# Wide attention: both heads of a pair in one step of pass one, with their low parts in the two halves of the contraction rows

## The chip, the cores and the metric

The kernel runs on one core of a Trainium2 chip. The metric is the device time of one execution in microseconds (us). Before the change three runs gave a median of 1946.57 us (1944.33 to 1949.03).

## What is computed

The program is a small two-layer model on x of 4 x 512 tokens x 128 channels: in layer 0 a wide grouped attention, a gated feed-forward, a narrow differential attention and the feed-forward again; in layer 1 a linear attention, a mixture of experts, a masked narrow attention and the experts again. The change touches the wide attention alone, which is, on the normalised x:

```
Q = (X @ Wq).reshape(n, s, 4, 4, 64)      # 4 groups of 4 heads, 64 wide
K = (X @ Wk).reshape(n, s, 4, 64)
V = (X @ Wv).reshape(n, s, 4, 64)
raw = einsum('bsgwe,btge->bstgw', Q, K / 8)
attn = softmax(raw, axis=t)
A = einsum('bstgw,btge->bsgwe', attn, V).reshape(n, s, 1024)
out = X + A @ Wpost
```

## The kernel before

The wide attention (`a_pe`, `a_act`, `a_dve`, `a_pool`, `a_sp`) works on NGA = 16 groups, one for each batch (4) and key group (4): four heads of 64 channels, 512 queries, 512 keys. A group has UNITS = 16 units. Unit u is one head and one block of 128 tokens: `unit(u)` gives the pair p of heads (0 for u < 8), the block i, and the head, of which j = u % 2 is the one within the pair. So units 2i and 2i+1 are the two heads of a pair on one block.

Each fp32 product is made of bf16 parts. A query is split into a high part and a low rest, a key likewise. `ka` holds in its 128 rows the high part of the keys in one half and their low part in the other; `st_a` holds the queries' high part twice, in both halves. One matmul of `st_a` with `ka` gives high x high plus high x low. `st_b` holds in rows 0 to 63 the queries' low part, and `kc[:, 0]` the keys' high part, for the second matmul. Rows 64 and 65 of `st_b` hold the negated row maxima in two parts, which pass two adds to the scores through rows of ones in `kc[:, 1]`; pass one meets zeros there in `kc[:, 0]`.

There are two passes. Pass one (`pass1`, L415 to L429) makes a unit's scores, queries in partitions, in one of two PSUM banks `score[u % 2]`: L427 is the matmul of the high parts (128 rows), L428 that of the lows (66 rows). VectorE takes the row maximum of it (`row_max`, L635 to L638), and `a_max` counts these. Pass two (L487 and L488) makes the transposed scores less their maximum in `tscore[u % 2]`; ScalarE takes the exponential (L597), GpSimd splits off its low part (L786), and `values` (L449, L455) multiplies with V and sums, once for four units, in matmuls of 32 columns, 32 matmuls a call.

TensorE's order is written out by hand in the loop at L475 to L500: first pass one of all units of group 0 and of the first LEAD_A = 8 of group 1 (here called the opening), then for every unit n: pass one of unit n + 24, pass two of unit n, and at set units `values` (u = 1, 5, 9, 13), the queries' projections of group g + 2 (L398, u = 2 and 6), the keys' (L393, u = 0 of even g), V's (L404, u = 12) and the output's (L412, u = 15). In pass one unit n waits for `a_max` to reach n - 1, which is the maximum of unit n - 2, the one that last filled its bank:

```
n = UNITS * g + u
if n >= 2:
    pe.wait_ge(sem("a_max"), n - 1)
```

VectorE's order (`a_dve`) follows the same loop: one `row_max` of unit n + 24 for each u, and behind it the other work of that u. This is `low_q` (L672, the low part of one head's queries of group g + 2) at u = 5, 6, 9, 10 for heads 0 to 3; `low_k` (L659) at u = 2 and 4 and `copy_k` (L665) at u = 3 and 12 of even g; `recip` (L686, L687) at u = 6; `negate` (L647, L648) at u = 7; `turn` (L653) at u = 8; `norm` (L695) at u = 11 and 13; `add` (L679) at u = 0. An engine carries out its own instructions in order; a wait holds back all that is behind it.

Of the kernel before, what the change touches and what calls it, by code (L numbers as in the profile page):

```python
# [27 lines left out]
HH = 4  # L28
D8 = 8
DA = 64  # L30
# [3 lines left out]
UNITS = HH * TPC  # L34
LEAD_A = 8
# [8 lines left out]
ALU = mybir.AluOpType  # L44
# [31 lines left out]
def build(nc, wide_w, x_in, wts, cst, vec, moe_w, stack_n, out):  # L76
    wofs, wn = offsets(W_COLS)
    kofs, kn = offsets(K_COLS)
    with ExitStack() as ctx:
# [5 lines left out]
        def sem(name):  # L85
            if name not in sems:
                sems[name] = ctx.enter_context(nc.semaphore(name))
            return sems[name]
# [53 lines left out]
        def ch(t, c):  # L142
            return t[:, c * T:(c + 1) * T]
# [14 lines left out]
        def bf_view(at, n):  # L158
            return arena[:, at:at + n // 2].bitcast(BF16)

        st_a = [bf_view(1024 * i, 2048).rearrange("p (h t) -> p h t", h=HH) for i in range(3)]
        st_b = [bf_view(3072 + 1024 * i, 2048).rearrange("p (h t) -> p h t", h=HH) for i in range(3)]
# [12 lines left out]
        pb = [pflat[:, 0:N], pflat[:, N:2 * N]]  # L175


        kc = [bf_view(6144 + 512 * i, 1024).rearrange("p (h t) -> p h t", h=2) for i in range(4)]
        ka = [bf_view(8192 + 256 * i, 512) for i in range(4)]
        p_low = [bf_view(9216 + 256 * i, 512) for i in range(P_SLOTS)]  # L180
# [16 lines left out]
        score = [ps[:, i, :] for i in range(2)]  # L197
# [139 lines left out]
        NGA = 16  # L337
# [3 lines left out]
        AT_K, AT_Q, AT_V, AT_PROJECT = 0, (2, 6), 12, 15  # L341
        NORM_AT, RECIP_U, NEGATE_U = (11, 13), 6, UNITS - 1 - LEAD_A

        def unit(u):

            p, i, j = u // PAIRS, u % PAIRS // 2, u % 2
            return p, i, 2 * p + j
# [28 lines left out]
        def a_pe(pe):  # L376
            def take(*job):
                bank, n, before = spare[job]
                if before and before[0] == "k":
                    pe.wait_ge(sem("a_klo"), before[1] + 2)  # L380
                if before and before[0] == "q":
                    pe.wait_ge(sem("a_qlo"), HH * before[1] + 2 * before[2] + 2)
                if before and before[0] == "v":
                    pe.wait_ge(sem("a_vwide"), 2 * before[1] + before[2] + 1)
                if before and before[0] == "project":
                    pe.wait_ge(sem("a_add"), before[1] + 1)
                return spare_bank[bank], sem(f"a_job{bank}")

            def project_k(g):

                bank, done = take("k", g, 0)
                at = (g % HH) * DA
                nc.tensor.matmul(bank, wide_k[:, at:at + P], ch(xn, g // HH), start=True, stop=True).then_inc(done, 1)  # L393

            def project_q(g, p):

                bank, done = take("q", g, p)
                nc.tensor.matmul(bank, wide_q[g % HH][:, p * P:(p + 1) * P], ch(xn, g // HH), start=True, stop=True).then_inc(done, 1)  # L398
# [15 lines left out]
                last.then_inc(done, 1)  # L414

            def pass1(g, u):
                m, (p, i, h) = g % 3, unit(u)
                q = slice(i * P, (i + 1) * P)
                if u == 0:
                    pe.wait_ge(sem("a_kset"), g + 1)  # L420
                if i == 0:
                    pe.wait_ge(sem("a_qlo"), HH * g + h + 1)
                    pe.wait_ge(sem("a_qcopy"), HH * g + h + 1)
                n = UNITS * g + u
                if n >= 2:
                    pe.wait_ge(sem("a_max"), n - 1)
                nc.tensor.matmul(score[u % 2], st_a[m][:, h, q], ka[g % 4], start=True, stop=False)  # L427
                nc.tensor.matmul(score[u % 2], st_b[m][0:DA + 2, h, q], kc[g % 4][0:DA + 2, 0, :], start=False,  # L428
                                 stop=True).then_inc(sem("a_s"), 1)  # L429

            def values(k):

# [32 lines left out]
            for p in range(2):  # L465
                project_q(0, p)
            pe.wait_ge(sem("a_zero"), 1)
            for u in range(UNITS):
                pass1(0, u)
                if u in (3, 7):  # L470
                    project_q(1, (u - 3) // 4)
            for u in range(LEAD_A):
                pass1(1, u)
            for g in range(NGA):
                m = g % 3  # L475
                for u in range(UNITS):
                    p, i, h = unit(u)
                    n = UNITS * g + u
                    ahead = n + UNITS + LEAD_A
                    if ahead < UNITS * NGA:  # L480
                        pass1(ahead // UNITS, ahead % UNITS)
                    if u == 0:
                        pe.wait_ge(sem("a_shput"), 16 * (g + 1))
                    if n >= 2:
                        pe.wait_ge(sem("a_exp"), n - 1)
                    q = slice(i * P, (i + 1) * P)
                    nc.tensor.matmul(tscore[u % 2], ka[g % 4][:, q], st_a[m][:, h, :], start=True, stop=False)  # L487
                    nc.tensor.matmul(tscore[u % 2], kc[g % 4][0:DA + 2, 1, q], st_b[m][0:DA + 2, h, :],  # L488
                                     start=False, stop=True).then_inc(sem("a_t"), 1)
                    if n >= 5 and n % 4 == 1:  # L490
                        values((n - 5) // 4)
                    if g + 2 < NGA:
                        if u == AT_K and g % 2 == 0:
                            project_k(g + 2)
                        if u in AT_Q:
                            project_q(g + 2, AT_Q.index(u))
                    if u == AT_V and v_half(g):
                        project_v(*v_half(g))
                    if u == AT_PROJECT and g >= 1:
                        project_out(g - 1)  # L500
# [118 lines left out]
            att_b.proj_act(act, att_b.jobs()[:att_b.first])  # L619

        def zero_dve(dve):
            for m in range(3):
                nc.vector.memset(st_b[m][DA:DA + 2, :, :], 0.0)
            for m in range(4):
                nc.vector.memset(kc[m][DA:DA + 2, 0, :], 0.0)
                last = nc.vector.memset(kc[m][DA:DA + 2, 1, :], 1.0)
            last.then_inc(sem("a_zero"), 1)

        def a_dve(dve):
# [32 lines left out]
            def copy_k(g):  # L662
                dve.wait_ge(sem("a_khi"), g + 1)
                r = slice(DA * (g % 2), DA * (g % 2) + DA)
                nc.vector.tensor_copy(kc[g % 4][0:DA, :, :], ka[g % 4][r].unsqueeze(1).broadcast_to([DA, 2, T])) \  # L665
                    .then_inc(sem("a_kset"), 1)

            def low_q(g, h):
                bank = job("q", g, h // 2)
                dve.wait_ge(sem("a_qhi"), HH * g + h + 1)  # L670
                r = slice(DA * (h % 2), DA * (h % 2) + DA)
                nc.vector.tensor_tensor(st_b[g % 3][0:DA, h, :], bank[r], st_a[g % 3][r, h, :], ALU.subtract) \  # L672
                    .then_inc(sem("a_qlo"), 1)

            def add(g):
                bank = job("project", g, 0)
# [25 lines left out]
            for h in range(HH):  # L702
                low_q(0, h)
# [10 lines left out]
            for g in range(NGA):  # L714
                for u in range(UNITS):
                    ahead = UNITS * (g + 1) + u + LEAD_A
# [1494 lines left out]
```

## Time and profile before

| | |
|---|---|
| median of 3 runs | 1946.57 us |
| the profiled execution, its own time | 1943.88 us |
| its span in the profile | 1942.1 us |
| mean granted TensorE clock, as a share of 2.4 GHz | 0.946 |
| TensorE busy (matmuls) | 1720.9 us, 89% |
| VectorE busy | 1237.4 us, 64% |
| ScalarE busy | 1041.7 us, 54% |
| GpSimd busy | 742.0 us, 38% |
| opening of the wide attention, first L427 to the first L487 | 34.06 to 59.87 us |
| its main loop | from 59.87 to about 487 us |

"Busy" counts matmuls with overlapping, modelled ends, so it isn't the share of a peak. The engines are PE (TensorE, with PEld for its weight loads), DVE (VectorE), ACT (ScalarE), POOL (GpSimd) and SP (SyncE, which issues DMAs). In a row of the timeline a number in brackets is the idle time of the engine just before, with what released it; where the next row begins before the one above has ended, the matmuls overlap in the pipeline, and start to start is what one costs.

### The profile page before, as it was taken

The page shows a single profiled execution, that of the slowest core. Times are in us where ns is not written, and L with a number is a line of the kernel's source. Part 1 is how long each engine was busy: PE and PEld are TensorE (multiplying, and loading weights), DVE is VectorE, ACT ScalarE, POOL GpSimd, SP SyncE. Part 2 cuts the span into 40 slices and gives each one's busy share as a digit, 9 for nine tenths or more (in the row PEclk, how much of TensorE's full clock was granted, in tenths as well). Part 3 has the DMA queues.
Part 4 walks back from the last instruction along what each step waited for, and adds up shares of the span by engine and source line. Part 5 has one row for each costly group of instructions (what it writes and reads, how often), then busy time and mean ns, then how long its engine had stood idle before and what let it go on. Part 6 is the DMA issues. An engine that isn't in the chain of part 4 may idle for free.

```text
span 1942.1 us, 29731 instructions
## 1 busy us (share of the span) xinstructions
PE 1720.9 (89%) x10914; PEld 669.1 (34%) x10914; DVE 1237.4 (64%) x1613; ACT 1041.7 (54%) x1462; POOL 742.0 (38%) x879
## 2 busy tenths in 40 slices
PE   5999999998668899999768869999969997799998
PEld 2343434433222222222224334444422222344443
DVE  4677766772478788888348245555568891455554
ACT  5456655664547677778666523333437775232332
POOL 1577777778131111111003035555520110355554
PEclk9899999999879999999889979999979998799999
DMA  5011100110143311211000011111113110101111
GB/s 229 2 24 24 25 13 24 24 25 24 36 141 108 114 56 52 63 50 42 13 1 1 0 32 30 38 32 37 56 55 113 55 56 14 34 33 32 32 32 32
DMA packets 74506, 87.77 MB, mean 45 GB/s; under 512 B 27432, under 2 KB 50352, under 8 KB 74128
## 3 DMA queue, kind: packets, MB, share of 16 engines
q1 hardware_dynamic: 74384, 86.13, 14.4%
q8 instruction: 78, 1.28, 0.3%
q14 instruction: 44, 0.36, 0.1%
HBM read 64.34 MB, written 21.11 MB: 44 GB/s over the span
## 4 chain that ended last, share of the span: by engine, by line
PE 38%; issue 20%; POOL 17%; DVE 10%; ACT 5%; SPq 4%; DMA 4%; POOLq 1%; DVEq 0%; ACTq 0%
POOL arena L2013 13%; PE ps L449 5%; DVE mx_n L1275 4%; PE ps L1168 3%; PE ps L427 3%; DMA rsum_n<-sq 2%; PE ps L428 2%; PE ps L1152 2%; PE ps L1140 2%; PE ps L487 2%; PE ps L488 2%; PE ps L244 2%; PE ps L1183 2%; PE ps L455 1%; POOL std L1345 1%
## 5 line engine op out<-in xcount | busy, mean ns | idle before, releaser
L1275 DVE TENSOR_REDUCE mx_n<-ps 128x2 f32<-128x1024 f32 x384 | 453.2, 1212 | 55.3 <-PE ps L1140 52.8
L2013 POOL TENSOR_TENSOR arena<-pbuf 128x512 bf16<-128x512 f32 x256 | 290.5, 1136 | 274.8 <-DVE pbuf L1957 274.6
L1899 ACT ACTIVATE pbuf<-ps 128x512 f32<-128x512 f32 x256 | 152.7, 597 | 379.4 <-PE ps L1824 379.4
L786 POOL TENSOR_TENSOR arena<-pbuf 128x512 bf16<-128x512 f32 x256 | 266.3, 1053 | 135.6 <-ACT pbuf L597 135.6
L1957 DVE TENSOR_TENSOR pbuf<-pbuf,ps 128x512 f32<-128x512 f32 x256 | 175.1, 684 | 211.6 <-PE ps L1824 168.6
L1262 ACT ACTIVATE pbuf<-ps 128x1024 f32<-128x1024 f32 x258 | 263.0, 1025 | 81.1 <-PE ps L1152 71.1
L1824 PE MATMUL ps<-arena,moe 128*128 128x512 bf16 (+1 forms) x768 | 292.3, 381 | 0.0
L597 ACT ACTIVATE pbuf<-ps 128x512 f32<-128x512 f32 x256 | 151.8, 597 | 183.6 <-PE ps L488 182.3
L638 DVE TENSOR_REDUCE mx<-ps 128x1 f32<-128x512 f32 x256 | 174.0, 685 | 113.0 <-PE ps L428 111.3
L1140 PE MATMUL ps<-arena 50*128 50x512 bf16 x768 | 154.5, 398 | 21.8 <-DMA arena<-n_k 10.0
L1168 PE MATMUL ps<-pbuf,arena 128*32 128x256 f32 x2064 | 167.7, 398 | 4.3 <-ACT sq L1236 4.1
L1152 PE MATMUL ps<-arena 58*128 58x512 bf16 x768 | 151.8, 392 | 15.1 <-DVE mx_n L1275 14.0
L1262 ACT ACTIVATE arena<-ps 128x1024 f32<-128x1024 f32 x126 | 128.6, 1025 | 41.6 <-PE ps L1152 36.7
L1373 POOL TENSOR_SCALAR shift_n<-mx_n 128x16 bf16<-128x16 f32 x48 | 12.7, 265 | 346.6 <-DVE mx_n L1275 346.6
L1822 PE MATMUL ps<-std,moe 128*128 128x512 bf16 x256 | 100.2, 391 | 15.4 <-DVE arena L1935 15.4
L427 PE MATMUL ps<-arena 128*128 128x512 bf16 x256 | 101.0, 394 | 10.3 <-DVE mx L638 8.6
L1824 PEld LDWEIGHTS ps<-arena,moe 128*128 128x128 bf16 x768 | 75.1, 98 | 101.1 <-issue 3.0
L1822 PE MATMUL ps<-xn,moe 128*128 (+1 forms) x256 | 100.4, 392 | 4.2 <-DVE pbuf L1957 4.2
L1822 PE MATMUL ps<-pbuf,moe 128*128 128x512 bf16 x256 | 99.5, 389 | 4.3 <-POOL arena L2013 4.3
L428 PE MATMUL ps<-arena 66*128 66x512 bf16 x256 | 100.8, 394 | 0.0
L1823 PE MATMUL ps<-xn,moe 128*128 (+1 forms) x256 | 100.4, 392 | 0.0
L1823 PE MATMUL ps<-std,moe 128*128 128x512 bf16 x256 | 100.0, 391 | 0.0
(256 smaller groups left out, 2649.7 us busy)
## 6 DMA issues: line engine op xcount, KB each, us to landing
arena<-e_w SPq DMA_DIRECT2D x64, 256.0 KB, 3.1
arena<-n_q SPq DMA_DIRECT2D x96, 96.0 KB
arena<-n_k SPq DMA_DIRECT2D x96, 96.0 KB
std<-a_rec SPq DMA_DIRECT2D x32, 256.0 KB, 3.9
moe<-moe_w SPq DMA_DIRECT2D x1, 6144.0 KB, 23.9
std<-n_rec SPq DMA_DIRECT2D x24, 256.0 KB
n_q<-arena SPq DMA_DIRECT2D x8, 384.0 KB, 2.9
n_k<-arena SPq DMA_DIRECT2D x8, 384.0 KB, 3.1
```

Of the source, the lines that this page charges most:

```text
L638: nc.vector.reduce_max(mx[:, i * HH + h:i * HH + h + 1], score[n % 2], AX.X).then_inc(sem("a_max"), 1)
L786: nc.gpsimd.tensor_tensor(p_low[n % P_SLOTS], p_all[n % P_SLOTS], parts(p_all[n % P_SLOTS])[:, :, 1], ALU.subtract).then_inc(sem("a_rest"), 1)
L1140: last = nc.tensor.matmul(bank[:, j, :], qs[m][r, p, i * P:(i + 1) * P], ks[m][r, p, :], start=True, stop=True)
L1152: last = nc.tensor.matmul(bank[:, j, :], ks[m][r, p, i * P:(i + 1) * P], qs[m][r, p, :], start=True, stop=True)
L1168: last = nc.tensor.matmul(n_o[32 * h:32 * h + 32, q], vn[g % 4][:, i, h, :], self.weights(g, i)[:, h, q], start=(i == 0 and g % 2 == 0 and ...
L1262: nc.scalar.activation(self.weights(g, i)[:, 2 * p:2 * p + 2, :], self.slot("a", n), ACT.Exp, scale=D8 ** -0.5) \
L1275: nc.vector.reduce_max(mx_n[:, g % 2, at:at + 2], self.slot("d", n), AX.X).then_inc(self.s("max"), 1)
L1822: nc.tensor.matmul(bank, expert(kind, e, f, 1), hi, start=start, stop=False)
L1823: nc.tensor.matmul(bank, expert(kind, e, f, 0), hi, start=False, stop=False)
L1824: return nc.tensor.matmul(bank, expert(kind, e, f, 1), lo, start=False, stop=stop)
L1957: nc.vector.tensor_tensor(hid[n % 4], gate_sb[n % 4], u_bank[n % 2], ALU.mult) \
L2013: nc.gpsimd.tensor_tensor(hid_rest[n % 4], hid[n % 4], parts(hid[n % 4])[:, :, 1], ALU.subtract) \
```

## The change

Pass one takes two units in one call. It waits for both banks to be free, then issues the two high products (128 rows), then the two low products: the even head's in rows 0 to 63 and the odd head's in rows 64 to 127. For that the odd heads' queries' lows are written twice by `low_q`, into rows 0 to 63 (where pass two reads them) and into rows 64 to 127, and `copy_k` copies the keys' high part into rows 64 to 127 of `kc[:, 0]` too. `low_at` counts the new number of `low_q`'s instructions. The zeroing of rows 64 and 65 falls away.

```diff
+        def low_at(g, h):
+
+            return 6 * g + (1, 2, 4, 5)[h] + h % 2
...
             def pass1(g, u):
-                m, (p, i, h) = g % 3, unit(u)
+
+                m, (p, i, first) = g % 3, unit(u)
                 q = slice(i * P, (i + 1) * P)
                 if u == 0:
-                    pe.wait_ge(sem("a_kset"), g + 1)
+                    pe.wait_ge(sem("a_kset"), 2 * g + 2)
                 if i == 0:
-                    pe.wait_ge(sem("a_qlo"), HH * g + h + 1)
-                    pe.wait_ge(sem("a_qcopy"), HH * g + h + 1)
+                    pe.wait_ge(sem("a_qlo"), low_at(g, first + 1))
+                    pe.wait_ge(sem("a_qcopy"), HH * g + first + 2)
                 n = UNITS * g + u
                 if n >= 2:
-                    pe.wait_ge(sem("a_max"), n - 1)
-                nc.tensor.matmul(score[u % 2], st_a[m][:, h, q], ka[g % 4], start=True, stop=False)
-                nc.tensor.matmul(score[u % 2], st_b[m][0:DA + 2, h, q], kc[g % 4][0:DA + 2, 0, :], start=False,
-                                 stop=True).then_inc(sem("a_s"), 1)
+                    pe.wait_ge(sem("a_max"), n)
+                for j in range(2):
+                    nc.tensor.matmul(score[j], st_a[m][:, first + j, q], ka[g % 4], start=True, stop=False)
+                for j in range(2):
+                    r = slice(DA * j, DA * j + DA)
+                    nc.tensor.matmul(score[j], st_b[m][r, first + j, q], kc[g % 4][r, 0, :], start=False, stop=True) \
+                        .then_inc(sem("a_s"), 1)
...
-            for u in range(UNITS):
+            for u in range(0, UNITS, 2):
                 pass1(0, u)
-                if u in (3, 7):
-                    project_q(1, (u - 3) // 4)
-            for u in range(LEAD_A):
+                if u in (2, 6):
+                    project_q(1, (u - 2) // 4)
+            for u in range(0, LEAD_A, 2):
                 pass1(1, u)
...
-                    if ahead < UNITS * NGA:
+                    if ahead < UNITS * NGA and u % 2 == 0:
                         pass1(ahead // UNITS, ahead % UNITS)
...
             def copy_k(g):
                 dve.wait_ge(sem("a_khi"), g + 1)
                 r = slice(DA * (g % 2), DA * (g % 2) + DA)
+                nc.vector.tensor_copy(kc[g % 4][DA:2 * DA, 0, :], ka[g % 4][r]).then_inc(sem("a_kset"), 1)
                 nc.vector.tensor_copy(kc[g % 4][0:DA, :, :], ka[g % 4][r].unsqueeze(1).broadcast_to([DA, 2, T])) \
                     .then_inc(sem("a_kset"), 1)
...
-                nc.vector.tensor_tensor(st_b[g % 3][0:DA, h, :], bank[r], st_a[g % 3][r, h, :], ALU.subtract) \
-                    .then_inc(sem("a_qlo"), 1)
+                for half in range(1 + h % 2):
+                    nc.vector.tensor_tensor(st_b[g % 3][DA * half:DA * half + DA, h, :], bank[r], st_a[g % 3][r, h, :],
+                                            ALU.subtract).then_inc(sem("a_qlo"), 1)
```

How the instructions stand on TensorE in the main loop, in group 0 from unit 10 up to pass one of unit 12. L427 and L428 are pass one's high and low matmul, L487 and L488 pass two's. Before:

```order
L427 MATMUL ps<-arena 128x512 [waits a_max]
L428 MATMUL ps<-arena 128x512
L487 MATMUL ps<-arena 128x512 [waits a_exp]
L488 MATMUL ps<-arena 128x512
L427 MATMUL ps<-arena 128x512 [waits a_max]
L428 MATMUL ps<-arena 128x512
L487 MATMUL ps<-arena 128x512 [waits a_exp]
L488 MATMUL ps<-arena 128x512
```

And in the changed kernel, where L434 are the two high matmuls, L437 the two low ones, L496 and L497 pass two's:

```order
L434 MATMUL ps<-arena 128x512 [waits a_max]
L434 MATMUL ps<-arena 128x512
L437 MATMUL ps<-arena 128x512 x2
L496 MATMUL ps<-arena 128x512 [waits a_exp]
L497 MATMUL ps<-arena 128x512
L496 MATMUL ps<-arena 128x512 [waits a_exp]
L497 MATMUL ps<-arena 128x512
```

One wait for `a_max` stands where two stood, ahead of both units' matmuls, and pass two of the two units now follows without pass one between them.

VectorE in group 1 from `low_q` at u = 5 to the second part of `negate` at u = 7. L638 is the row maximum, L672 `low_q`, L686 and L687 `recip`, L647 and L648 `negate`. Before:

```order
L672 TENSOR_TENSOR arena<-ps,arena 64x512 [waits a_qhi,a_job0]
L638 TENSOR_REDUCE mx<-ps 128x1 [waits a_s]
L672 TENSOR_TENSOR arena<-ps,arena 64x512 [waits a_qhi,a_job0]
L686 TENSOR_TENSOR rsum<-rsum_parts 128x16 [waits a_gath]
L687 RECIPROCAL rsum<-rsum 128x16 [waits dve_chain]
L638 TENSOR_REDUCE mx<-ps 128x1 [waits a_s]
L647 TENSOR_SCALAR shift_n<-mx 128x16 [waits a_turned,a_max]
L648 SCALAR_TENSOR_TENSOR shift_n<-mx,shift_n 128x16 [waits dve_chain]
```

And in the changed kernel, where L644 is the row maximum, L680 `low_q`, L694 and L695 `recip`, L653 and L654 `negate`:

```order
L680 TENSOR_TENSOR arena<-ps,arena 64x512 [waits a_qhi,a_job0]
L644 TENSOR_REDUCE mx<-ps 128x1 [waits a_s]
L680 TENSOR_TENSOR arena<-ps,arena 64x512 [waits a_qhi,a_job0]
L680 TENSOR_TENSOR arena<-ps,arena 64x512
L694 TENSOR_TENSOR rsum<-rsum_parts 128x16 [waits a_gath]
L695 RECIPROCAL rsum<-rsum 128x16 [waits dve_chain]
L644 TENSOR_REDUCE mx<-ps 128x1 [waits a_s]
L653 TENSOR_SCALAR shift_n<-mx 128x16 [waits a_turned,a_max]
L654 SCALAR_TENSOR_TENSOR shift_n<-mx,shift_n 128x16 [waits dve_chain]
```

Between the maxima of units 6 and 7 there were three instructions and are now four; the second `low_q` of an odd head is the new one.

## Rows read from the trace of the kernel before

**Rows 1.** Windows: busy time of each engine (instructions), TensorE's granted clock, DMA share, GB/s.
```profile
60.00:450.00 390.00, 381.43 (x2897) 158.67 (x2895) 274.18 (x424) 234.95 (x419) 287.74 (x315) 1.00 0.08 20
```

**Rows 2.** Timeline of PE, group 5, units 6 to 12: start us, us, instruction, idle before.
```profile
204.43 0.39 PE L427 MATMUL ps<-arena 128*128 128x512 bf16 x1
...
205.31 1.02 PE L398 MATMUL ps<-xn,arena 128*128 128x512 f32 x2
...
207.04 0.38 PE L427 MATMUL ps<-arena 128*128 128x512 bf16 x1
...
208.41 0.38 PE L427 MATMUL ps<-arena 128*128 128x512 bf16 x1 [0.33 <-DVE mx L638]
...
211.28 0.39 PE L427 MATMUL ps<-arena 128*128 128x512 bf16 x1
...
213.04 0.38 PE L427 MATMUL ps<-arena 128*128 128x512 bf16 x1
```

**Rows 3.** Timeline of DVE over the same units, and one row four groups later.
```profile
205.07 0.69 DVE L638 TENSOR_REDUCE mx<-ps 128x1 f32<-128x512 f32 x1 [1.79 <-PE ps L428]
205.79 0.69 DVE L672 TENSOR_TENSOR arena<-ps,arena 64x512 bf16<-64x512 f32 x1
206.51 0.74 DVE L686 TENSOR_TENSOR rsum<-rsum_parts 128x16 f32<-128x16 f32 x1
...
207.57 0.69 DVE L638 TENSOR_REDUCE mx<-ps 128x1 f32<-128x512 f32 x1
...
211.92 0.69 DVE L638 TENSOR_REDUCE mx<-ps 128x1 f32<-128x512 f32 x1 [0.48 <-PE ps L428]
...
213.37 0.69 DVE L638 TENSOR_REDUCE mx<-ps 128x1 f32<-128x512 f32 x1
...
315.56 0.73 DVE L686 TENSOR_TENSOR rsum<-rsum_parts 128x16 f32<-128x16 f32 x1
```

**Rows 4.** Waits from 60 to 450 us: us in total, times, longest.
```profile
PEld ps L449 <- POOL arena L786: 12.4, 23, 0.7
```

**Rows 5.** Timeline of PE in the narrow attention: 50-row matmuls between 128-row ones.
```profile
561.03 1.02 PE L936 MATMUL ps<-xn,wsb 128*128 128x512 f32 x2
561.99 0.39 PE L1140 MATMUL ps<-arena 50*128 50x512 bf16 x2
562.31 1.13 PE L936 MATMUL ps<-xn,wsb 128*128 128x512 f32 x2
```

**Rows 6.** Timeline of PE in the opening: first L427, unit 2's, and unit 24's.
```profile
34.06 0.38 PE L427 MATMUL ps<-arena 128*128 128x512 bf16 x1 [0.24 <-DVE arena L672]
...
37.76 0.39 PE L427 MATMUL ps<-arena 128*128 128x512 bf16 x1 [2.57 <-DVE mx L638]
...
59.06 0.58 PE L427 MATMUL ps<-arena 128*128 128x512 bf16 x1
```

**Rows 7.** The instructions of L665, copy_k: duration ns min/median/max.
```profile
L665 DVE COPY arena<-arena x16: 407/436/1018, 32.7 to 407.7; 64x1024 bf16<-64x1024 bf16 x16
```

**Rows 8.** Timeline of PE: three gaps of the narrow attentions.
```profile
641.71 0.39 PE L1152 MATMUL ps<-arena 58*128 58x512 bf16 x2 [2.04 <-DVE mx_n L1275]
...
666.10 0.39 PE L1152 MATMUL ps<-arena 58*128 58x512 bf16 x2 [1.60 <-DVE mx_n L1275]
...
868.57 0.70 PE L1183 MATMUL ps<-std,wsb 128*128 128x256 f32 x2 [1.95 <-POOL std L1345]
```

**Rows 9.** Windows around gaps of PE; the clock is the third number from the end.
```profile
34.00:44.00 10.00, 6.66 (x22) 1.90 (x22) 8.42 (x14) 5.99 (x11) 0.00 (x0) 1.00 0.00 0
44.00:60.00 16.00, 13.97 (x33) 2.60 (x34) 12.89 (x22) 1.61 (x3) 0.00 (x0) 0.58 0.01 3
640.00:652.00 12.00, 8.47 (x76) 2.53 (x76) 9.44 (x10) 6.14 (x6) 2.10 (x5) 1.00 0.39 122
668.00:671.40 3.40, 3.40 (x25) 0.59 (x24) 2.75 (x3) 1.71 (x2) 0.18 (x1) 0.51 0.34 110
869.30:872.70 3.40, 3.40 (x24) 0.55 (x22) 1.70 (x2) 1.92 (x2) 0.00 (x0) 0.50 0.14 46
```

More of the change, by code:

```diff
@@ L381, in take @@
                 if before and before[0] == "q":
-                    pe.wait_ge(sem("a_qlo"), HH * before[1] + 2 * before[2] + 2)
+                    pe.wait_ge(sem("a_qlo"), low_at(before[1], 2 * before[2] + 1))
                 if before and before[0] == "v":
@@ L621, in zero_dve @@
         def zero_dve(dve):
-            for m in range(3):
-                nc.vector.memset(st_b[m][DA:DA + 2, :, :], 0.0)
             for m in range(4):
-                nc.vector.memset(kc[m][DA:DA + 2, 0, :], 0.0)
                 last = nc.vector.memset(kc[m][DA:DA + 2, 1, :], 1.0)
```

## The prediction

> **What bounds the kernel now.** I read first the windows, for the stage that the change touches. From 60 to 450 us TensorE is busy 381 of 390 us at a granted clock of 1.00, while VectorE has 274, ScalarE 235 and GpSimd 288 us [rows 1]. So TensorE sets the pace, and what it waits for adds to the time. Then I read TensorE's timeline over half a group. From unit 10's pass one to unit 12's there are eight matmuls of 512 columns in 211.28 to 213.04, 0.22 us each start to start; from unit 6's to unit 8's there are eight and one fp32 projection in 2.61 us, so the projection costs 0.86 [rows 2]. From unit 8's to unit 9's it takes 1.37 where four matmuls need 0.87: 0.50 us of waiting, for a row maximum. VectorE's timeline tells why. Between the maxima of units 6 and 7 stand one `low_q` (0.72 start to start) and `recip` (1.06, from 206.51 to 207.57), so the maximum of unit 7 ends only at 208.26, and TensorE's next matmul starts 0.15 later, at 208.41 [rows 2, 3]. A group takes (315.56 - 206.51) / 4 = 27.26 us [rows 3]. The kernel lives from the two score banks: TensorE fills one while VectorE reads the other.
>
> **The change: what TensorE saves.** Each pair of units needs two high products and two low ones. If the two lows run side by side, one slot of 0.22 us goes, 128 times: 27.8 us. The nearest rows say that they do: in the narrow attention two 50-row matmuls, in rows 0 and 64, are followed by the next 128-row one after 0.32 us (561.99 to 562.31), not after 0.44 [rows 5]. But 0.32 is not 0.22 either: leaving the form costs 0.10, and entering it too, since the second of the two L936 starts at 561.46, is through 0.43 later at 561.89, and the next starts at 561.99 [rows 5]. All neighbours of the two lows are 128-row matmuls, so a pair costs 0.22 + 0.32 + 0.32 = 0.85 us (unrounded) for 0.87. The sum takes 0.03 us a pair: 116 pairs of the main loop, -3 us. The bounds are -28 (no cost of the switch) and +14 (0.22 more a pair, lows not side by side).
> The Trainium skill, TensorEngine Tiling (Array Packing), section Theoretical Speedup, promises up to 2x where the contraction is at most 64, which is the 27.8 us; its Key Properties say that a change of the tiling mode drains the engine. The two 0.10 us agree with the second.
>
> **What it makes TensorE wait.** Before, unit n waited for the maximum of n - 2. Now a pair waits for both maxima of the pair before, and VectorE can't begin on these until the whole pair is through. Filling and reading take turns. TensorE's path from one pair's first matmul to the next pair's is the pair (0.85), four of pass two (0.87) and what else stands there. VectorE's path is: 0.95 until the first maximum begins (0.64 now, from 204.43 to 205.07 [rows 2, 3], and 0.31 since the lows start behind two highs and a switch), 0.72 for that maximum, what stands between the two, 0.69 for the second, 0.15 to TensorE: 2.51 us plus what stands between. What stands behind the second hides under the next pair. The longer path counts:
> - Units 6 and 7: between the maxima `low_q` of head 1, now twice (1.44), and `recip` (1.06): 5.01 us. TensorE's own path is 2.61 - 0.03 = 2.58. **It waits 2.43 us** at unit 8. From the trace directly: unit 6's pass one to the end of unit 7's maximum is 3.83 us now (204.43 to 208.26), and 0.31 + 0.72 + 0.15 come on top.
> - Units 10 and 11: `low_q` of head 3 twice (1.44): 3.95 us. TensorE's own path is 1.76 - 0.03 = 1.73. **It waits 2.22 us** at unit 12. Here 211.28 to 213.37 + 0.69 is 2.78 now [rows 2, 3].
> - Units 2 and 3 in even groups: `low_k` (as long as `low_q`): 3.23 against 2.58, so 0.65 us.
> - Elsewhere TensorE's path is longer. Units 0, 4, 8 and 12 have `values` in it (over 3.5 us), unit 14 the output's projection (two of 0.86, so 3.4), and between their maxima stands at most one instruction of 0.7.
>
> `low_q` runs for groups 2 to 15, in the loop's first 14 groups; `recip` is missing in the first. So: 13 x 2.43 + 1 x 1.37 + 14 x 2.22 + 7 x 0.65 = 68.6 us. What goes: the 0.50 at unit 9, 14 times (7.0), and the waits ahead of unit 13 and of its `values`, since the new wait at unit 12 gives the other engines time; I take a third of the 12.4 us that `values`' loads wait for GpSimd [rows 4], 4 us. With the 3 us saved, the main loop gains **+55 us**. GpSimd (288 of 390 us) and ScalarE have more room in a longer group, so I cost them at nothing. VectorE's new instructions come to 32 x 0.7 + 16 x about 0.3 (`copy_k`'s second copy has half the elements of one whose median is 0.44 [rows 7]) = 27 us; what isn't counted above lies behind a second maximum and is covered by the next pair.
>
> **The opening.** There is no pass two to fill TensorE, so each of its 12 pairs takes VectorE's path. Now it goes from 34.06 to 59.06 [rows 6]. Then: the first pair waits for three `low_q` and the second copy, 34.06 + 1.44 + 0.3 = 35.8. Twelve turns of 2.51 are 30.1. Between maxima or ahead of them come three more `low_q` of group 0 (1.1 uncovered), `copy_k` (0.75) and two doubled `low_q` (2.9): 70.6, or +11.5. TensorE's clock falls in this stretch already (0.58 from 44 to 60 [rows 9]); at half of it a pair's 0.95 becomes 1.62, for some seven pairs: 4.7 more. **+16 us**, between 11 and 18.
>
> **The clock in the main loop.** It is 1.00 now. New gaps of 2.0 to 2.3 us (a wait less the pipeline's overlap) may change that, and no row of this stage shows it. The nearest are idle gaps of TensorE elsewhere. After 2.57 us in the opening the clock stayed at 1.00 up to 44 us, and it did around the one of 2.04 us [rows 6, 8, 9]; after 1.60 and 1.95 us it was at half, 0.51 and 0.50, for about 3.4 us soon after [rows 8, 9]. Two of four; as the loop runs densely again behind a gap, I take four in ten: 11 of the 27 large waits, each with 3.4 us at half clock, in which 1.7 us of work are lost: **+19 us**. The bounds are 0 and, with a fall at each and some lasting twice as long, 27 x 2.6 = +70.
>
> **The sum.** 55 + 16 + 19 = +90 us. The profiled execution took 1943.9 us, which becomes 2034; it lies 2.7 below the median of the runs, so I forecast **2037 us** (+4.6%). The stages behind shift as a whole and are costed at nothing.
>
> **The rivals.**
> - *The same waits, no fall of the clock.* For it: 2.57 us of idleness left it at 1.00. Against it: 1.60 us didn't. 1946.6 + 71 = **2018 us**.
> - *The clock falls at nearly every wait.* For it: two long waits in each group where there was none. Against it: at half clock TensorE fills the gaps itself. 2018 + 70 = **2088 us**.
> - *Faster: side by side without the turns.* If VectorE's work between the maxima were no longer than TensorE's path, the saved slot would count. It decides at the point where what stands between two maxima is under 0.07 us at units 6 and 7 (2.58 - 2.51); there are 2.5. Only if the waits came out otherwise than the order of instructions says would it be 1946.6 - 28 = **1919 us**, or with the switches 1943.
> - *The lows don't run side by side.* The pair then costs 0.22 us more on both paths: the waits stay, and the 116 pairs give 25 us at most, 2062. Rows 5 speak against it.
>
> **How the numbers follow.** The turns with falls of the clock in between: 0.62. No fall: 0.17. Falls at nearly every wait: 0.10. Lows one after the other: 0.04. Side by side without waits: 0.04, and 0.03 for a net effect near nothing, by something overlooked. A difference of 0.2% (4 us) is about what a measurement can tell from none. Faster 0.04, same 0.02, slower 0.94. The range for 8 in 10 goes from 2005 (no fall, the opening at +11, and each large wait 0.3 us shorter than my path says) to 2072 (about 20 falls at 2.6).
>
> **What would show it.** In the changed profile: the idle time of TensorE's first high matmul, released by the row maximum, near 2.2 us at unit 8 and 2.0 at unit 12 (the overlap taken off), nothing like it at units 10 and 14; a group of some 31 us at full clock for 27.3; the two lows starting within 0.01 us of each other and 0.32 us in and out; the first pass two at about 75 us for 59.9; VectorE busy some 27 us more in this stage. It is wrong if TensorE isn't kept waiting at unit 12 of each group, or if a group takes 27 us or less.

## The result and the profile after

The changed kernel takes 2033.67 us (median of 4 runs, 2030.55 to 2039.03) against 1945.62 (4 runs); the ratio is 1.0453 with a 95% interval of 1.0424 to 1.0481. The forecast was 2037. The experiments below ran on three chips, and each ratio there is to the kernel before on the same chip (medians 1948.33, 1951.12 and 1945.00 us); one execution of it took 2468.57 us at a granted clock of 0.643 and is in none of the ratios.

The profiled execution took 2035.86 us with a span of 2034.0, which is 91.9 more than before. I cut both spans at the first and at the last matmul of pass two (the second of its two). Windows, with the columns of [rows 1]. Before:

```profile
60.30:484.50 424.20, 408.43 (x3139) 167.90 (x3138) 281.55 (x435) 250.23 (x449) 317.01 (x347) 0.99 0.09 21
484.50:1942.00 1457.50, 1274.08 (x7676) 486.63 (x7674) 923.49 (x1124) 766.15 (x975) 418.67 (x521) 0.94 0.15 46
```

After:

```profile
75.70:569.20 493.50, 425.82 (x3137) 149.18 (x3136) 280.90 (x477) 249.57 (x449) 320.14 (x347) 0.95 0.07 18
569.20:2034.00 1464.80, 1283.86 (x7676) 489.54 (x7674) 923.80 (x1124) 766.72 (x975) 418.99 (x521) 0.93 0.15 46
```

The opening is 15.4 us longer, the main loop 69.3 (493.5 for 424.2), and all behind it 7.3. In the main loop VectorE has 42 instructions more and as many busy us as before; TensorE is busy 86% of the time for 96%. So this isn't an engine with more work, but one that waits. Its timeline over units 6 to 14 of a group, which answers to [rows 2] (L434 high products, L437 lows, L496 and L497 pass two):

```profile
243.32 0.60 PE L434 MATMUL ps<-arena 128*128 128x512 bf16 x2
243.86 0.39 PE L437 MATMUL ps<-arena 64*128 64x512 bf16 x2
244.18 0.39 PE L496 MATMUL ps<-arena 128*128 128x512 bf16 x1
...
245.70 0.38 PE L497 MATMUL ps<-arena 66*128 66x512 bf16 x1
247.78 0.59 PE L434 MATMUL ps<-arena 128*128 128x512 bf16 x2 [1.70 <-DVE mx L644]
...
251.51 0.61 PE L434 MATMUL ps<-arena 128*128 128x512 bf16 x2
...
253.04 0.38 PE L497 MATMUL ps<-arena 66*128 66x512 bf16 x1
255.40 0.60 PE L434 MATMUL ps<-arena 128*128 128x512 bf16 x2 [1.98 <-DVE mx L644]
...
260.00 0.60 PE L434 MATMUL ps<-arena 128*128 128x512 bf16 x2
```

Ahead of unit 8 it takes 2.08 us from 245.70 to the next start, for 0.22 when nothing waits: 1.86 us of waiting, and the same in 13 groups. Ahead of unit 12 it is 2.36, so 2.14 us, in 14 groups. Units 10 and 14 don't wait. The form of the pair is there too: 0.32 us from the lows (243.86) to pass two (244.18). The second L434 starts 0.22 us behind the first and the lows 0.32 behind that one, which makes the 0.54 from 243.32 to 243.86; the two lows start within 0.003 us of each other. A group in which the clock doesn't fall takes 30.4 us (odd) or 31.6 (even, with the keys' projection and `low_k`).

VectorE over the same units, which answers to [rows 3]:

```profile
244.28 0.69 DVE L644 TENSOR_REDUCE mx<-ps 128x1 f32<-128x512 f32 x1 [2.08 <-PE ps L437]
245.00 1.42 DVE L680 TENSOR_TENSOR arena<-ps,arena 64x512 bf16<-64x512 f32 x2
246.45 0.17 DVE L694 TENSOR_TENSOR rsum<-rsum_parts 128x16 f32<-128x16 f32 x1
246.66 0.25 DVE L695 RECIPROCAL rsum<-rsum 128x16 f32<-128x16 f32 x1
246.94 0.69 DVE L644 TENSOR_REDUCE mx<-ps 128x1 f32<-128x512 f32 x1
...
252.48 0.69 DVE L644 TENSOR_REDUCE mx<-ps 128x1 f32<-128x512 f32 x1 [1.71 <-PE ps L437]
253.20 1.42 DVE L680 TENSOR_TENSOR arena<-ps,arena 64x512 bf16<-64x512 f32 x2
254.65 0.69 DVE L644 TENSOR_REDUCE mx<-ps 128x1 f32<-128x512 f32 x1
```

From the pair's first matmul at 243.32 the maximum begins 0.96 us later, two `low_q` take 1.45, and 0.15 us after the second maximum's end (247.63) TensorE goes on. One number differs from the path of the prediction: `recip` takes 0.49 us (246.45 to 246.94), not 1.06, since its addition takes 0.17 us for 0.74. That is the whole difference at unit 8. More of it below.

The opening, which answers to [rows 6]:

```profile
35.61 0.75 PE L434 MATMUL ps<-arena 128*128 128x512 bf16 x2 [2.01 <-ACT arena L555]
...
55.92 1.03 PE L434 MATMUL ps<-arena 128*128 128x512 bf16 x2 [2.95 <-DVE mx L644]
...
73.80 1.01 PE L434 MATMUL ps<-arena 128*128 128x512 bf16 x2 [1.47 <-DVE mx L644]
...
75.28 0.61 PE L496 MATMUL ps<-arena 128*128 128x512 bf16 x1
```

And TensorE's clock, at 1.2 GHz for 0.50, in the opening and in the first two falls of the main loop:

```profile
35.00:75.00 40.00, 21.09 (x56) 3.82 (x56) 23.51 (x39) 6.45 (x11) 0.00 (x0) 0.60 0.01 1
97.40:104.20 6.80, 6.43 (x40) 1.71 (x38) 1.83 (x4) 2.19 (x4) 3.05 (x4) 0.50 0.00 0
128.10:131.50 3.40, 3.31 (x9) 1.49 (x10) 2.64 (x5) 0.74 (x2) 1.40 (x3) 0.50 0.00 0
```

There are ten such falls in the main loop, eight of 3.4 and two of 6.8 us, 41 us in all at half clock. Each begins 1.9 to 3.5 us after a long wait for a row maximum began. An eleventh, of 3.4 us, stands at the loop's very end (565.0), behind the last of these waits by 50 us; the kernel before has that one too (480.2), and no other begins in its main loop.

### The profile page after: what moved, and what is told of

Same layout as the page of the kernel before. It is cut to its first block, busy times and chain, and to the rows that moved or that the text cites. A ratio compares the mean times of both kernels' runs of the same rounds, so it can differ in the third digit from the quotient of the medians.

```text
span 2034.0 us, 29740 instructions
## 1 busy us (share of the span) xinstructions
PE 1748.5 (86%) x10914; PEld 652.4 (32%) x10914; DVE 1236.7 (61%) x1654; ACT 1041.7 (51%) x1462; POOL 745.4 (37%) x879
## 4 chain that ended last, share of the span: by engine, by line
PE 39%; issue 19%; POOL 15%; DVE 12%; DMA 5%; ACT 5%; SPq 4%; POOLq 1%; DVEq 0%; ACTq 0%
POOL arena L2021 12%; PE ps L458 5%; PE ps L1176 4%; DVE mx_n L1283 3%; PE ps L434 3%; PE ps L1160 3%; PE ps L1148 2%; DMA rsum_n<-sq 2%; PE ps L496 2%; DVE arena L680 2%; PE ps L437 2%; DVE mx L644 2%; PE ps L497 2%; PE ps L245 2%; PE ps L1191 2%
## 5 line engine op out<-in xcount | busy, mean ns | idle before, releaser
L1907 ACT ACTIVATE pbuf<-ps 128x512 f32<-128x512 f32 x256 | 152.8, 597 | 379.4 <-PE ps L1832 379.4
L644 DVE TENSOR_REDUCE mx<-ps 128x1 f32<-128x512 f32 x256 | 171.7, 686 | 196.3 <-PE ps L437 194.0
L606 ACT ACTIVATE pbuf<-ps 128x512 f32<-128x512 f32 x256 | 147.6, 596 | 265.7 <-PE ps L497 264.3
L434 PE MATMUL ps<-arena 128*128 128x512 bf16 x256 | 82.8, 407 | 74.9 <-DVE mx L644 72.9
L1830 PE MATMUL ps<-std,moe 128*128 128x512 bf16 x256 | 100.2, 392 | 15.7 <-DVE arena L1943 15.7
L496 PE MATMUL ps<-arena 128*128 128x512 bf16 x256 | 101.2, 395 | 1.6 <-ACT pbuf L606 1.6
L497 PE MATMUL ps<-arena 66*128 66x512 bf16 x256 | 101.1, 395 | 0.0
```

The costliest lines, as they stand in the source:

```text
L644: nc.vector.reduce_max(mx[:, i * HH + h:i * HH + h + 1], score[n % 2], AX.X).then_inc(sem("a_max"), 1)
L1830: nc.tensor.matmul(bank, expert(kind, e, f, 1), hi, start=start, stop=False)
L1907: nc.scalar.activation(gate_sb[n % 4], g_bank[n % 2], ACT.Silu).then_inc(sem("e_silu"), 1)
```

## The experiments

Two theories were to be told apart at first. The turns: TensorE and VectorE take turns at both banks, so what VectorE does between two maxima adds to TensorE's path. The rivals: VectorE's added work as such, and the change of form between 128-row and 64-row matmuls.

**Lows one after the other.** The pair and its wait stay; both lows go through rows 0 to 63, so nothing is written twice.

```diff
-                    r = slice(DA * j, DA * j + DA)
+                    r = slice(0, DA)
...
-                nc.vector.tensor_copy(kc[g % 4][DA:2 * DA, 0, :], ka[g % 4][r]).then_inc(sem("a_kset"), 1)
...
-                for half in range(1 + h % 2):
+                for half in range(1):
```

> The pair stays, with its one wait for both maxima, but both low products run one after the other in rows 0 to 63, so the second low_q of odd heads and the second copy of copy_k fall away. Theory (the turns): VectorE's path at units 6 and 7 is 0.85 + 0.72 + 0.72 + 0.46 (recip as the changed trace has it) + 0.69 + 0.15 = 3.59 us against TensorE's 2.61, so the start-to-start gap ahead of unit 8 falls from 2.08 to about 1.2 us, ahead of unit 12 from 2.36 to about 1.6. Smaller gaps bring fewer falls of the clock. Sum: -22 (waits) +3 (no saved slot) -6 (opening) -17 (clock): about 1990 us, still some 45 above the kernel before. Rival 1 (the change of form between 128-row and 64-row matmuls is what costs): the high and low products alternate with 128-row matmuls as before only in rows, so this says little for it alone. Rival 2 (VectorE's added work as such, 27 us): 2034 - 27 = 2007 us, gaps unchanged in size.

Measured: 2027.52 us (2 runs), 1.0414 (1.0369 to 1.0459). That is far from 1990, for two reasons. I had forgotten that the lows still have 64 rows, so both changes of form remain, and a pair now costs 1.06 us (0.22 and 0.31 to the first low, 0.23 to the second, 0.31 to pass two). And the gap ahead of unit 8 was 2.02 us, not 1.2: the addition in `recip` took 1.05 us, although `low_q` in front of it was 0.72 shorter. Ahead of unit 12, where there is no `recip`, the gap fell from 2.36 to 1.42, the size that the turns give: 0.72 less between the maxima, and 0.20 more of its own work on TensorE's path. In group 0, which has no `recip`, unit 8's fell from 1.59 to 0.65.

**Second low_q left out.**

```diff
-            return 6 * g + (1, 2, 4, 5)[h] + h % 2
+            return HH * g + h + 1
...
+            for m in range(3):
+                nc.vector.memset(st_b[m][DA:2 * DA, :, :], 0.0)
+            for m in range(4):
+                nc.vector.memset(kc[m][DA:2 * DA, 0, :], 0.0)
...
-                nc.vector.tensor_copy(kc[g % 4][DA:2 * DA, 0, :], ka[g % 4][r]).then_inc(sem("a_kset"), 1)
...
-                for half in range(1 + h % 2):
+                for half in range(1):
```

> The changed kernel with the two lows side by side, but the second low_q of the odd heads and the second copy of copy_k are left out: rows 64 to 127 hold zeros, so the maxima of odd heads are taken of scores that lack their low product. Theory (the turns): what stands between the maxima is 0.72 us shorter at units 6 and 10, so the gap ahead of unit 8 is 2.08 - 0.72 = 1.36 us and ahead of unit 12 2.36 - 0.72 = 1.64 us; 27 x 0.72 = 19 us less, 5 in the opening, and some of the clock's falls (up to 17): 1993 to 2010 us. Rival (the change of form costs, not the waits): the pairs are the same, so about 2034 us.

Measured: 2009.76 us (2 runs), 1.0323 (1.0278 to 1.0367), with the pairs' form unchanged. The gap ahead of unit 12 is 1.63, as the turns say to 0.01; group 0's ahead of unit 8 is 0.87 for 1.59, again 0.72 less; in the other groups it is 2.02. The same addition is late there:

```profile
L697 DVE TENSOR_TENSOR rsum<-rsum_parts x16: 163/840/842, 114.3 to 553.7; 128x16 f32<-128x16 f32 x16
```

(min, median and max in ns; in the changed kernel the median is 176.) The main loop has four falls of the clock for eleven (one at its very end in both). Only 32 `low_q` and 16 copies of VectorE's work were left out; the pairs' form stayed, so the 24 us that this kernel is faster aren't saved there.

**64-row lows in the kernel before**, unit by unit, to price the change of form alone.

```diff
-                nc.tensor.matmul(score[u % 2], st_b[m][0:DA + 2, h, q], kc[g % 4][0:DA + 2, 0, :], start=False,
+                nc.tensor.matmul(score[u % 2], st_b[m][0:DA, h, q], kc[g % 4][0:DA, 0, :], start=False,
```

> The kernel before, unit by unit and with its own wait, but with the low product in 64 rows instead of 66. It isolates the change of form: each of the 256 units then goes from a 128-row matmul to a 64-row one and back. Theory (0.10 us each way, as in the rows of the narrow attention): 232 units of the main loop x 0.20 = +46 us, less a few us of waits that this hides: about 1985 us, with 0.32 us from the high to the low product and from the low one to the next. Rival (a single 64-row matmul between 128-row ones costs nothing more): 1945 us.

Measured: 1981.52 us (2 runs), 1.0178 (1.0134 to 1.0221). The rows show it:

```profile
240.45 0.38 PE L427 MATMUL ps<-arena 128*128 128x512 bf16 x1
240.76 0.39 PE L428 MATMUL ps<-arena 64*128 64x512 bf16 x1
241.08 0.39 PE L487 MATMUL ps<-arena 128*128 128x512 bf16 x1
241.30 0.38 PE L488 MATMUL ps<-arena 66*128 66x512 bf16 x1
```

The steps are 0.31 and 0.32 us with the 64-row form between them, and 0.22 with the 66-row one. Two rows fewer cost 0.20 us a unit. Over 232 units that is 46 us, of which the main loop shows 34 (458.0 for 424.2): in places where TensorE waited before, the added time falls into the wait, as ahead of unit 9, where the step shrinks from 0.71 to 0.31 us.

**The long waits filled with work.**

```diff
+                    if g < NGA - 2 and u in (8, 12):
+                        pe.wait_ge(sem("a_exp"), n - 1)
+                        for _ in range(7 if u == 8 else 4):
+                            nc.tensor.matmul(tscore[0], ka[g % 4][:, 0:P], st_a[m][:, h, :], start=True, stop=True)
```

> The changed kernel with work added in the two long waits: 7 matmuls of 512 columns ahead of unit 8's pair and 4 ahead of unit 12's, in groups 0 to 13, into a bank that pass two overwrites; no result changes. Theory (the gaps make the clock fall): the granted clock stays at 1.00 through the main loop, in which the changed kernel has 10 falls that last 41 us in all; half of 41 us of work comes back, about 17 to 20 us, so 2015 us although 14 x 11 matmuls were added; the gaps ahead of units 8 and 12 are filled, not longer. Rival (the falls have another cause, or cost nothing since TensorE waits anyway): 2034 us or more, with the falls still there.

Measured: 2015.57 us (4 runs), 1.0348 (1.0312 to 1.0383): 18 us below the changed kernel, though 154 matmuls were added.

```profile
244.68 1.68 PE L492 MATMUL ps<-arena 128*128 128x512 bf16 x7
246.54 0.59 PE L434 MATMUL ps<-arena 128*128 128x512 bf16 x2 [0.19 <-DVE mx L648]
```

The main loop takes 477.3 us for 493.5, and no fall begins in it (the opening's lasts for its first 4.6 us):

```profile
78.20:555.50 477.30, 433.64 (x3231) 159.09 (x3291) 280.87 (x477) 249.32 (x449) 321.28 (x347) 1.00 0.08 19
```

From group 1 on the stretches around units 8 and 12 are as long as in the changed kernel to 0.01 us, wherever no fall touches them there. So the gaps bring the falls of the clock, and these cost 16 us: less than half of the 41, since part of the added time falls into waits.

**VectorE's other work behind the second maximum.**

```diff
-                        if u == 2 and g % 2 == 0:
+                        if u == 3 and g % 2 == 0:
                             low_k(g + 2)
...
-                        if u in (5, 6, 9, 10):
-                            low_q(g + 2, (5, 6, 9, 10).index(u))
+                        if u in (5, 9):
+                            low_q(g + 2, u // 4 * 2 - 2)
+                            low_q(g + 2, u // 4 * 2 - 1)
...
-        NORM_AT, RECIP_U, NEGATE_U = (11, 13), 6, UNITS - 1 - LEAD_A
+        NORM_AT, RECIP_U, NEGATE_U = (11, 13), 7, UNITS - 1 - LEAD_A
```

> The changed kernel with VectorE's other work put behind the second maximum of a pair: low_q of heads 0 and 1 at u = 5 and of heads 2 and 3 at u = 9, recip at u = 7, low_k at u = 3. TensorE's order and VectorE's amount of work stay. Theory (the turns, and what stands between the maxima): the gap ahead of unit 8 falls from 2.08 to 0.22 us, ahead of unit 4 from 0.77 to 0.22, ahead of unit 12 from 2.36 to about 1.0 (2.51 against 1.73, plus 0.22). Main loop -25.6 -4.4 -30 + 14 x 0.78 = -49 us, and no fall of the clock is left in it, -19: about 1966 us. Rival (VectorE's added 27 us, or the change of form, costs the time wherever it stands): about 2034 us.

Measured: 1990.25 us (4 runs), 1.0200 (1.0163 to 1.0236). The main loop falls from 493.5 to 445.4 us with the same instructions in it, so it is their place that costs, not their number. I had expected 24 less. TensorE still waits ahead of unit 8 (0.41 us, now for ScalarE's copy of the queries), 1.0 ahead of unit 12 since three `low_q` at u = 9 are more than the cover there, and ahead of unit 14 2.2 us in two groups and 0.1 to 0.5 in five, since `norm` now waits for the DMA that follows `recip`. Against the expectation these make about 14 us of the 20 that the main loop is longer than I had put down. The main loop, and `norm` in one group:

```profile
75.70:521.10 445.40, 398.81 (x3077) 146.95 (x3137) 294.80 (x477) 248.62 (x449) 315.40 (x347) 0.99 0.08 20
```

```profile
239.33 0.69 DVE L703 TENSOR_TENSOR std<-sq,std 128x512 f32<-128x512 f32 x1 [3.17 <-DMA std<-a_rec]
```

**The opening in single units.** Group 0 and the first half of group 1 go by a `single(g, u)` that waits for `a_max` n - 1 and takes 64-row lows in rows 0 to 63.

```diff
-            for u in range(0, UNITS, 2):
-                pass1(0, u)
+            for u in range(UNITS):
+                single(0, u)
...
-            for u in range(0, LEAD_A, 2):
-                pass1(1, u)
+            for u in range(LEAD_A):
+                single(1, u)
```

> The changed kernel, but the opening (group 0 and half of group 1) takes unit by unit, with the wait for the maximum of unit n - 2, as the kernel before; low products in rows 0 to 63; the main loop stays in pairs. Theory: the first pass two comes at about 63 us for 75.3 (two doubled low_q are still there), so 12 us less: 2021 us. Rival (the opening is long for VectorE's added work alone): first pass two at 71 us or later.

Measured: 2030.35 us (2 runs), 1.0411 (1.0370 to 1.0452), the first pass two's second matmul at 70.8 us, for 75.7. The expectation missed, and neither theory as put there explains it. From 56 to 67 us each unit took 1.08 us with TensorE never idle: at half clock a high and a low product with two changes of form cost 0.54 each. In this stretch TensorE bounds the opening and not VectorE.

**The pairs with 66-row lows**, one after the other, and nothing written twice (the second copy and the second `low_q` are left out as in the first run, and rows 64 and 65 are zeroed as in the kernel before): the turns alone.

```diff
-                    r = slice(DA * j, DA * j + DA)
+                    r = slice(0, DA + 2)
```

> Pairs, with the one wait for both maxima, but the lows as before: 66 rows, one after the other, so no change of form, no second low_q, no second copy. It is the turns alone. Theory: a pair costs 0.87 us; the gap ahead of unit 8 is near the 2.02 of the run with 64-row lows one after the other, ahead of unit 12 about 1.5 us, and a pair is 0.19 shorter than there: 2010 us, 65 above the kernel before with nothing changed but the grouping and its wait. Rival (the doubled work or the change of form make the loss): 1946 to 1960 us.

Measured: 2012.88 us (2 runs, 2004.93 and 2020.84), 1.0322 (1.0272 to 1.0372). From the first pass one to pass two the opening takes 36.7 us (26.2 before, 40.1 with the change), the main loop 470.0 (424.2 and 493.5):

```profile
73.60:543.60 470.00, 408.97 (x3077) 166.43 (x3137) 268.06 (x435) 249.23 (x449) 318.38 (x347) 0.98 0.08 19
```

So the grouping and its wait account for 46 of the 69 us in the main loop, with the falls of the clock that they bring (five for eleven), and for 10 of the 14 in the opening, while every matmul and every VectorE instruction is as before. The steps are 2.02 us ahead of unit 8 in 13 groups and 1.52 ahead of unit 12 in 14. The two runs differ by 16 us, and the trace is of the slower one, whose last stages take 18 us more than before; so this reading rests on the two stretches and not on the total.

**recip one unit earlier, in the kernel before.**

```diff
-        NORM_AT, RECIP_U, NEGATE_U = (11, 13), 6, UNITS - 1 - LEAD_A
+        NORM_AT, RECIP_U, NEGATE_U = (11, 13), 5, UNITS - 1 - LEAD_A
```

> The kernel before with recip at u = 5 for u = 6, that is behind the maximum of unit 5 and low_q, where VectorE has 1.8 us of idle time. Theory (TensorE's only wait for a row maximum in a group is made by recip between the maxima of units 6 and 7): the gap ahead of unit 9 falls from 0.71 to 0.22 us in 13 groups, 13 x 0.49 = 6.4 us, 1939 us. Rival: the wait goes to another unit (values wait 0.2 to 0.3 us for GpSimd, which stays behind), and less than 3 us come.

Measured: 1945.09 us (12 runs) beside 1951.12 for the kernel before on that chip, 0.9969 (0.9949 to 0.9989): 0.3% faster. The step from unit 8's pass two to unit 9's pass one is 0.22 us in all groups (0.71 before). The main loop in the trace takes 417.6 us for 424.2. Not all of this is the wait: a group is 0.36 us shorter and not 0.49, which is 4.7 us in 13 groups, and this trace lacks the fall of the clock at the loop's end.

**GpSimd's subtraction cut to 8 columns**, in the kernel before.

```diff
+            for i in range(P_SLOTS):
+                nc.gpsimd.memset(p_low[i], 0.0)
...
-                    nc.gpsimd.tensor_tensor(p_low[n % P_SLOTS], p_all[n % P_SLOTS], parts(p_all[n % P_SLOTS])[:, :, 1],
+                    nc.gpsimd.tensor_tensor(p_low[n % P_SLOTS][:, 0:8], p_all[n % P_SLOTS][:, 0:8], parts(p_all[n % P_SLOTS])[:, 0:8, 1],
```

> The kernel before, with GpSimd's subtraction of each unit (the low part of the exponentials) cut from 512 columns to 8; the other low parts are zeros, so that part of the product with V is left out. It asks why VectorE's addition of 16 columns in recip took 0.73 us in 12 groups of the kernel before, each time ending 0.03 us behind an instruction of GpSimd, and 0.17 in the changed kernel. Theory (a VectorE instruction with both operands in SBUF is held while a GpSimd instruction runs): the addition takes 0.17 to 0.2 us in all 16 groups, the first part of negate 0.17 to 0.2 for 0.69, and the gap ahead of unit 9 falls from 0.71 to 0.22 us; with the waits of values for GpSimd gone too, some 10 to 13 us less than before, about 1935 us. Rival (the 0.73 has to do with the DMA that wrote its operand): it stays at 0.73.

Measured: 1930.37 us (8 runs) beside 1945.00 on that chip, 0.9929 (0.9899 to 0.9958). The addition (0.73 us in 13 groups of the trace before, not 12) is short in all 16 groups, and unit 9 doesn't wait any more:

```profile
L686 DVE TENSOR_TENSOR rsum<-rsum_parts x16: 165/174/176, 95.9 to 476.2; 128x16 f32<-128x16 f32 x16
```

**A second placement of VectorE's work** in the changed kernel.

```diff
-        NORM_AT, RECIP_U, NEGATE_U = (11, 13), 6, UNITS - 1 - LEAD_A
+        NORM_AT, RECIP_U, NEGATE_U = (11, 13), 5, UNITS - 1 - LEAD_A
...
-                        if u == 2 and g % 2 == 0:
+                        if u == 3 and g % 2 == 0:
                             low_k(g + 2)
...
-                        if u in (5, 6, 9, 10):
-                            low_q(g + 2, (5, 6, 9, 10).index(u))
+                        for h in range(HH):
+                            if u == (5, 7, 9, 9)[h]:
+                                low_q(g + 2, h)
```

> The changed kernel with VectorE's work behind second maxima once more, but recip at u = 5 and low_q of heads 0 to 3 at u = 5, 7, 9, 9, low_k at u = 3; in the earlier run of that kind recip stood at u = 7, and norm then waited 3.2 us for the DMA that follows it. Theory (the turns): gaps of 0.22 ahead of unit 8, about 1.2 ahead of unit 12, no wait of norm for a DMA; main loop 8 to 12 us shorter than in that run: about 1980 us, still 30 above the kernel before (14 x 1.0 at unit 12, 15 in the opening). Rival (the change could be made to pay by placing VectorE's work): 1946 us or less.

Measured: 2010.60 us (4 runs), 1.0336 (1.0285 to 1.0387), where the first placement had 1.0200:

```profile
245.62 0.97 PE L434 MATMUL ps<-arena 128*128 128x512 bf16 x2 [2.25 <-DVE arena L680]
```

The pair taken at u = 8 is the first of group g + 2, and it needs the lows of heads 0 and 1. With head 1's at u = 7, behind `negate`, they come too late, and the wait is 2.4 us in each group. Ahead of unit 12 it fell to 0.56 us, less than expected. The rival (1946 us or less) fell in both placements, but neither was free of a wait of its own. What the changed kernel could reach with the best order isn't shown. Nor does a run keep the pair but wait for its two banks one after the other, so how much of the loss is the single wait and how much the grouping of the matmuls stays open.

## Why the prediction held, and where it was off

- **TensorE sets the pace, and the turns cost.** Held. Pairs with 66-row lows lose 10 us in the opening and 46 in the main loop with nothing else changed, and moving VectorE's work gives 48 us of the loop back.
- **The two lows side by side, 0.10 us in and out.** Held: the trace has 0.31 and 0.32, and the kernel before with 64-row lows pays it alone. A pair costs 0.86 us (243.32 to 244.18) for 0.88 (half of the 1.76 in [rows 2]), so 116 pairs save 2 us and not 3.
- **2.43 us at unit 8.** The mechanism was right and the size off: 1.86. The term that was mis-sized is `recip`, 1.06 in the sum and 0.49 in the trace. Its length depends on what GpSimd does then.
- **2.22 us at unit 12, 0.65 at unit 4 of even groups.** 2.14 and 0.55. An eighth wait of 0.56 us at unit 4 stands in group 14, where there is no `low_k` but no queries' projection on TensorE's path either.
- **"The 0.50 at unit 9, 14 times (7.0)."** It was there 13 times, since group 0 has no `recip`, 0.49 us each: 6.4.
- **"The waits ahead of unit 13 and of its `values` go" (-4 us).** This step missed. The 0.2 us ahead of unit 13 went, but `values` at u = 13 waits more: in groups without V's projection 0.85 us, or 0.69, for 0.30. The first `values` of a pair of heads needs the bank that `copy_out` empties, and ScalarE does that behind unit 12's exponential. In the changed kernel the pass two of units 12 and 13 come back to back behind the long wait, with pass one no longer between them:

```profile
226.50 0.38 PE L497 MATMUL ps<-arena 66*128 66x512 bf16 x1
227.66 0.64 PE L458 MATMUL ps<-pbuf,parts_out 128*32 128x512 bf16 x8 [0.79 <-issue]
```

  ScalarE's `copy_out` in this group:

```profile
226.97 0.59 ACT L578 ACTIVATE sq<-ps 128x512 f32<-128x512 f32 x1
```

  It ends at 227.56, 0.10 ahead of the matmul. The release is read from these two rows; no run took it apart. Summed over 14 groups it is 4 us more. With 1.7 gained ahead of unit 13 and 1.2 at `values` of u = 5 the other waits come to 1 us more, where I had 4 less.
- **The clock, +19 us with 11 falls.** Ten falls; the run with filled gaps puts them at 16 us. The number of falls was a guess from four gaps, and that it came so near is luck.
- **The opening, +16.** 15.4, but the parts differ. At half clock a turn took 2.93 to 3.05 us, and the sum has 2.51 + 0.67 = 3.18; the clock was at half for 33 of the 40 us, longer than the seven pairs that I had put down.
- **"VectorE busy some 27 us more in this stage."** This sign failed: 280.9 us for 281.6. The 28 second `low_q` and the 14 copies add 23 us, and other instructions took 24 less in all: `norm` (32.8 us before, 25.5 after), `recip`'s addition (10.2, 3.0), `negate`'s first part (9.6, 3.8) and the first copy of `copy_k` (9.8, 5.9). All four kinds read SBUF alone, and with GpSimd's subtraction cut they take 23.8, 2.6, 2.6 and 8.1 us: before, they were held by GpSimd.
- **The stages behind, nothing.** They are 7.3 us longer in the profiled execution, with the same instructions and busy times that differ by the clock alone (0.93 for 0.94). Among the other runs this stretch took 1456.9 to 1461.2 us where units go singly and 1457.6 to 1475.5 where they go in pairs, one trace of each, so that the change may have a part in it or the moments at which the clock falls. It stays open.

The sum of the main loop as measured: 13 x 1.86 + 1.37 + 14 x 2.14 + 8 x 0.55 = 59.9 us of new waits, 4 at `values` of u = 13, 16 by the clock, less 6.4, 1.7 and 1.2 of waits that went and 2 of slots: about 69 of the 69.3. The total met the forecast partly because the errors cancel: the waits and the clock came to 12 us less than put down, the other waits, the slots and the last stages to about 14 more.

## What to carry to other kernels

Where two engines hand two buffers back and forth, taking both in one step, behind a wait for both, turned an overlap into turns here. Before grouping, add up for each group what the consumer does between its two reads, and set it against what the producer has to do meanwhile; the difference is the loss, whatever the group saves. And a matmul form that is saved by tiling rows has to be worth two changes of form: between 128-row matmuls a pair of 64-row ones saved 0.02 us here, not 0.22.

## What the runs showed of the hardware

A VectorE instruction on 16 columns that reads two SBUF operands took 0.73 us in 13 groups of the kernel before, and in each of them ended 0.03 us behind a GpSimd instruction that had begun first. VectorE's row is in [rows 3] (206.51, ending 207.25); GpSimd's:

```profile
206.18 1.04 POOL L786 TENSOR_TENSOR arena<-pbuf 128x512 bf16<-128x512 f32 x1 [1.09 <-ACT pbuf L597]
```

In the changed kernel VectorE comes to it 0.09 us before GpSimd's instruction ends, and it takes 0.17; where 0.72 us of work ahead of it fell away, it took 0.84 to 1.05, so the saving went into the hold. With GpSimd's work cut, it is 0.17 in all groups. The Trainium skill, SBUF — State Buffer, section SBUF: two separate sides, says that VectorE and GpSimd share a port pair which one of them holds for a whole instruction, while the other waits; this case agrees. A median duration is then no price: the least, 0.17 us here, is the work, the rest is a wait for another engine, and it changes with any shift.

In the changed kernel's main loop the clock fell after idle gaps of TensorE of 1.7 to 2.0 us, but not after each: 27 such gaps went with ten falls, and each time it was back at 2.4 GHz after 3.4 or 6.8 us. In the opening, with gaps of 1.4 to 3.0 us between short bursts, it stayed at half for 27 us.
